# Feed-forward batch by batch, the next batch's cross attention placed inside it

**Profile.** How to read it: one execution, slowest core, us unless ns; L and a number is a source line. 1 busy time by engine, 2 the same in 40 slices (tenths; PEclk the granted TensorE clock), 3 DMA queues, 4 the chain that set the end, 5 groups by cost and what they waited for, 6 DMA issues and landing times.

```text
span 1481.4 us, 22169 instructions
## 1 busy us (share of the span) xinstructions
PE 1253.0 (85%) x7384; PEld 1035.7 (70%) x7384; DVE 709.5 (48%) x1228; ACT 577.0 (39%) x1010; POOL 661.7 (45%) x416
## 2 busy tenths in 40 slices
PE   5546627887999999999953778799999999999998
PEld 2236617766788878888742556688888888888886
DVE  5369996395444444444437997442222222222222
ACT  1446622434576666677642433231211122121111
POOL 0089923324666766576637772122323132231311
PEclk9878975699999999999985888899999999999999
DMA  7088620321799998898957561201101010100002
GB/s 240 21 253 245 182 72 1 114 72 50 227 290 299 292 284 274 285 289 270 274 190 225 158 198 42 85 1 43 39 5 43 0 42 0 42 0 0 0 29 86
DMA packets 90437, 194.96 MB, mean 132 GB/s; under 512 B 13200, under 2 KB 29584, under 8 KB 90384
## 3 DMA queue, kind: packets, MB, share of 16 engines
q1 hardware_dynamic: 77744, 152.83, 32.0%
q0 software_dynamic: 12640, 41.43, 9.6%
HBM read 160.67 MB, written 33.55 MB: 131 GB/s over the span
## 4 chain that ended last, share of the span: by engine, by line
PE 60%; DVE 7%; DMA 4%; POOL 4%; issue 3%; ACT 1%; SPq 1%; DVEq 0%; ACTq 0%; POOLq 0%
PE pB L1528 9%; PE pB L1529 8%; PE pB L1530 8%; PE pA L1528 4%; PE pA L1529 4%; PE pA L1530 4%; PE pA L1669 3%; DMA xr<-Xt,rowtok 3%; POOL G L741 2%; PE pD L1700 2%; DVE X L1382 2%; PE pD L1530 2%; PE pC L1530 2%; PE pC L1529 2%; PE pD L1529 2%
## 5 line engine op out<-in xcount | busy, mean ns | idle before, releaser
L767 POOL TENSOR_TENSOR fh_lo<-fh,fh_hi 128x512 fp32r<-128x512 f32 x64 | 81.6, 1297 | 400.0 <-ACT fh_hi L1021 400.0
L693 POOL TENSOR_TENSOR gu_lo<-gu_raw,gu_hi 128x1536 fp32r<-128x1536 f32 x49 | 171.1, 3493 | 136.4 <-ACT gu_hi L885 136.4
L1487 DVE TENSOR_TENSOR fh<-fsg,pB 128x512 f32<-128x512 f32 x64 | 44.0, 688 | 321.6 <-ACT fsg L1017 321.6
L1017 ACT ACTIVATE fsg<-pA 128x512 f32<-128x512 f32 x64 | 38.4, 600 | 404.7 <-PE pB L1530 404.7
L1528 PE MATMUL pB<-gu_hi,x_hi 128*128 128x384 f32 x440 | 161.5, 367 | 4.2 <-DVE x_lo L1295 4.2
L1529 PE MATMUL pB<-gu_lo,x_hi 128*128 128x384 f32 x440 | 151.4, 344 | 0.0
L1530 PE MATMUL pB<-gu_hi,x_lo 128*128 128x384 f32 x440 | 151.3, 344 | 0.0
L1295 DVE TENSOR_TENSOR x_lo<-pA,x_hi 128x512 fp32r<-128x512 f32 x110 | 75.8, 690 | 131.2 <-ACT x_hi L897 131.1
L713 POOL DMA_INDIRECT xr<-Xt,rowtok x94 | 97.4, 1037 | 21.2 <-issue 16.9
L1528 PE MATMUL pA<-f_hi,w_hi 128*128 128x512 f32 x256 | 100.4, 392 | 0.0
L1529 PE MATMUL pA<-f_lo,w_hi 128*128 128x512 f32 x256 | 100.1, 391 | 0.0
(11 more groups left out here) (279 smaller groups left out, 3094.5 us busy)
## 6 DMA issues: line engine op xcount, KB each, us to landing
gu_raw<-gate_upT SPq DMA_DIRECT2D x49, 768.0 KB
Ys<-yo SPq DMA_DIRECT2D x94, 256.0 KB, 4.7
Mb<-M_dram SPq DMA_DIRECT2D x8, 2048.0 KB, 11.9
dn_raw<-downT SPq DMA_DIRECT2D x98, 128.0 KB
dn_raw<-downT SPq DMA_DIRECT2D x49, 192.0 KB
X<-x SPq DMA_DIRECT2D x4, 1024.0 KB, 12.1
ctxTb<-ctxT SPq DMA_DIRECT2D x4, 1024.0 KB, 13.3
cx<-ctx SPq DMA_DIRECT2D x16, 256.0 KB, 6.2
```

Of the source, the lines that this page charges most:

```text
L693: pool.tensor_tensor(gu_lo[:, p], gu_raw[:, p], gu_hi[:, p].bitcast(F32), ALU.subtract).then_inc(gw_lo, 1)
L767: pool.tensor_tensor(fh_lo[:, k % 2, j], fh[:, j], fh_hi[:, k % 2, j].bitcast(F32), ALU.subtract).then_inc(fh_lo_ready, 1)
```

**Old kernel.**

| what | value |
|---|---|
| time, median of 3 runs (lowest, highest) | 1483.0 us (1480.04, 1487.82) |
| profiled execution: its own time, its span | 1483.12 us, 1481.4 us |
| busy: TensorE, VectorE, GpSimd, ScalarE | 1253.0, 709.5, 661.7, 577.0 us |
| mean granted TensorE clock | 0.919 |
| TensorE busy in 760 to 800 us | 4.31 of 40 us |
| TensorE busy in 840 to 860, 880 to 900, 920 to 940 us | 9.49, 10.21, 12.61 of 20 us |
| TensorE busy in 1060 to 1480 us, granted clock | 415.94 of 420 us, 1.00 |

**Computes.**

```python
# x: (4, 512, 512), ctx_2048: (4, 512, 512), hidden size 2048
x = x + xattn0(layernorm(x), ctx, ctx)        # gated linear attention
x = x + experts(layernorm(x))                 # routed (top 4 of 16) + shared
# second layer, on one batch b of (n=512 tokens, m=512 features)
def xattn1(Q, K, V):
    s = sigmoid(einsum('bdn,bdm->bnm', Q, K) / sqrt(512))
    return einsum('bvn,bnm->bvm', V, s)
def ffn1(x, w_gate, w_up, w_down):
    return (silu(x @ w_gate.T) * (x @ w_up.T)) @ w_down.T
x = x + xattn1(layernorm(x), ctx, ctx)
x = x + ffn1(layernorm(x))
```

**Patch.** The feed-forward runs over the batches and, within a batch, over the 8 blocks; unit v is batch v // 8, block v % 8. Each unit loads and splits its own weights, in two buffers, gate and up apart from down. The cross attention of batch b+1 is spread over the 8 units of batch b: one tile of 128 tokens is gathered in each of blocks 0 to 3 and combined one block later; scores are made in block 5, the output in block 6, the norm and turn for the feed-forward in block 7. These products use the four banks of the down product. Batch 0's attention stays ahead of the feed-forward and is taken tile by tile; its splits of keys, values and first weight block, and their loads, move into the last steps of the expert stage. The barrier behind the attention stage is gone, and all loops of this part are unrolled.

```diff
+            def load_gu(v):
+                blk, p = v % NBLK, v % 2
+                if v >= 2:
+                    sp.wait_ge(fgu, HCB * (v - 1))
+                sp.dma_start(wgu_raw[:, p, 0], w_gateT[blk]).then_inc(wgu_loaded[p], 16)
+                sp.dma_start(wgu_raw[:, p, 1], w_upT[blk]).then_inc(wgu_loaded[p], 16)
...
+                    load_gu(0)
+                    load_dn(0)
...
+            load_gu(1)
+            load_dn(1)
...
-            def load_block(i, p):
-                blk = 2 * i + p
-                sp.wait_ge(fw_hi, done(blk - 2))
-                sp.wait_ge(fw_lo, done(blk - 2))
-                for m, w in enumerate((w_gateT, w_upT, w_downT)):
-                    sp.dma_start(w_raw[p][:, m], w[bass.ds(blk, 1)].rearrange("o p f -> p (o f)")).then_inc(fw_loaded[p], 16)
...
+            for v in range(UNITS):
+                b, blk, nb = unit(v)
+                if blk == 0 and nb < B:
+                    sp.wait_ge(s_done, KC * nb)
+                    load_k(nb)
+                    sp.wait_ge(o_done, CPB * nb)
+                    load_v(nb)
+                if v + 2 < UNITS:
+                    load_gu(v + 2)
+                if v >= 1 and v + 1 < UNITS:
+                    load_dn(v + 1)
+                if blk == 0 and b >= 1:
+                    store_out(b - 1)
...
+            def wgu_split(v):
+                p = v % 2
+                pool.wait_ge(wgu_hi_made, v + 1)
+                pool.tensor_tensor(wgu_lo[:, p], wgu_raw[:, p], wgu_hi[:, p].bitcast(F32), ALU.subtract).then_inc(wgu_lo_made, 1)
+
+            def wdn_split(v):
+                p = v % 2
+                pool.wait_ge(wdn_hi_made, v + 1)
+                pool.tensor_tensor(wdn_lo[:, p], wdn_raw[:, p], wdn_hi[:, p].bitcast(F32), ALU.subtract).then_inc(wdn_lo_made, 1)
...
-            def w_split(i, m):
-                p, blk = m % 2, 2 * i + m
-                pool.wait_ge(fw_hi, done(blk))
-                pool.tensor_tensor(w_lo[p][:, :, :], w_raw[p][:, :, :], w_hi[p][:, :, :].bitcast(F32), ALU.subtract).then_inc(fw_lo, 1)
...
+            for t in range(CPB):
+                gather(t)
+            for v in range(UNITS):
+                b, blk, nb = unit(v)
+                if v + 1 < UNITS:
+                    wgu_split(v + 1)
+                if v >= 1:
+                    wdn_split(v)
+                if nb < B and blk < CPB:
+                    gather(CPB * nb + blk)
+                if nb < B and blk == 4:
+                    k_split(nb)
+                if nb < B and blk == 5:
+                    v_split(nb)
+                h_split(v)
...
+                if not looped and k == 3:
+                    k_split(0)
+                if not looped and k == 4:
+                    v_split(0)
             h_split(0, HALVES - 1)
+            wgu_split(0)
             y_keep(0, HALVES - 2, True)
             y_keep(0, HALVES - 1, True)
+            wdn_split(0)
...
+            def gated(v):
                 for j in range(HCB):
-                    act.wait_ge(fgu, done(HCB * v + j))
-                    act.wait_ge(fh_ready, done(HCB * v + j - 2))
+                    act.wait_ge(fgu, HCB * v + j + 1)
+                    if v >= 1:
+                        act.wait_ge(fh_lo_ready, HCB * (v - 1) + j + 1)
...
+            for v in range(UNITS):
+                b, blk, nb = unit(v)
+                if nb < B and blk == 5:
+                    q_split(nb)
+                if v + 1 < UNITS:
+                    wgu_split(v + 1)
+                if v >= 1:
+                    wdn_split(v)
+                gated(v)
+                if nb < B:
+                    if blk == 0:
+                        k_split(nb)
+                        v_split(nb)
+                    if blk == 4:
+                        std_x(nb)
+                    if blk == 5:
+                        for n in range(KC):
+                            s_gate(nb, n, tbank(n))
+                    if blk == 6:
+                        std_f(nb)
+                    if blk == 7:
+                        f_split(nb)
...
+            for v in range(UNITS):
+                b, blk, nb = unit(v)
+                if nb < B:
+                    if blk in range(1, CPB + 1):
+                        tiles = range(CPB * nb + blk - 1, CPB * nb + blk)
+                        combine(tiles)
+                        stats_x(tiles)
+                    if blk == CPB:
+                        measure(nb)
+                    if blk == 5:
+                        queries(nb)
+                    if blk == 7:
+                        norm_f(nb)
+                gate_f(v)
+                if nb < B:
+                    if blk == 5:
+                        for n in range(KC):
+                            s_rest(nb, n)
+                    if blk == 6:
+                        for i in range(CPB):
+                            add_x(nb, i, tbank(i))
+                        for i in range(CPB):
+                            stats_f(nb, i)
+                        measure_f(nb)
+                    if blk == 7:
+                        f_split(nb)
+                if v >= 1:
+                    add_f(v - 1)
+            add_f(UNITS - 1)
 
 
         @block.tensor
...
+            def pieces(v):
+                b, blk, nb = unit(v)
+                if nb == B or blk < 5:
+                    return
+                pe.wait_ge(fadd, CPB * (v - 1))
+                if blk == 5:
+                    for n in range(KC):
+                        s_of(nb, n, tbank(n))
+                if blk == 6:
+                    for i in range(CPB):
+                        o_of(nb, i, tbank(i))
+                if blk == 7:
+                    f_turn(nb)
...
+            def down_f(v):
+                q, p = v % 2, v % 2
+                pe.wait_ge(fh_lo_ready, HCB * (v + 1))
+                pe.wait_ge(wdn_lo_made, v + 1)
                 for tt in range(CPB):
-                    pe.wait_ge(fadd, done(4 * v + tt - 4, 4))
+                    if v >= 1:
+                        pe.wait_ge(fadd, CPB * (v - 1) + tt + 1)
+                    if v + 1 < UNITS:
+                        pieces_kept(v + 1, tt)
...
+            for v in range(UNITS):
+                gate_up_f(v)
+                pieces(v)
+                if v >= 1:
+                    down_f(v - 1)
+            down_f(UNITS - 1)
```

More of the change, by code:

```diff
@@ L11 @@
 from contextlib import ExitStack, contextmanager
-from itertools import chain
 import concourse.bass as bass
@@ L270, in build @@
[L270 to L287, removed]
+        k_hi = a4("k_hi", [P, CPB, E], F32R)
+        v_hi = a4("v_hi", [P, KC, S], F32R)
+        wgu_hi = a4("wgu_hi", [P, 2, 2, KC * BLK], F32R)
+        wgu_raw = Arena(nc, a4.at)("wgu_raw", [P, 2, 2, KC * BLK])
+        wgu_lo = a4("wgu_lo", [P, 2, 2, KC * BLK], F32R)
+        wdn_hi = a4("wdn_hi", [P, 2, HCB * E], F32R)
@@ new lines, in build @@
+        wdn_raw = Arena(nc, a4.at)("wdn_raw", [P, 2, HCB * E])
+        wdn_lo = a4("wdn_lo", [P, 2, HCB * E], F32R)
+        assert a4.at <= a2.at, (a4.at, a2.at)
+        r1_hi = a4.at + 4 * KC * 512
+        r_hi = a4("r_hi", [P, 2, KC, 512], F32R)
+        r1_lo = a4.at + 4 * KC * 512
+        r_lo = a4("r_lo", [P, 2, KC, 512], F32R)
+        s_hi = a4("s_hi", [P, KC, E], F32R)
+        sf = Arena(nc, a4.at)("sf", [P, KC, E])
+        s_lo = a4("s_lo", [P, KC, E], F32R)
+        first_g = [Arena(nc, r1_hi)("g2", [P, TOPK, E]), Arena(nc, r1_lo)("g3", [P, TOPK, E])]
@@ L290, in build @@
+        G = a4("G", [P, 2, TOPK, E])
+        qf = a4("qf", [P, CPB, E])
+        xn4 = qf
+        fsg = a4("fsg", [P, HCB, 512])
+        fh_hi = a4("fh_hi", [P, 2, HCB, 512], F32R)
+        fh_lo = a4("fh_lo", [P, 2, HCB, 512], F32R)
+        a5 = Arena(nc, max(a3.at, a4.at))
+        k_raw = Arena(nc, a5.at)("k_raw", [P, CPB, E])
+        k_lo = a5("k_lo", [P, CPB, E], F32R)
+        v_raw = Arena(nc, a5.at)("v_raw", [P, KC, S])
+        v_lo = a5("v_lo", [P, KC, S], F32R)
         sp_note, pool_note, act_note, dve_note = sem("sp_note"), sem("pool_note"), sem("act_note"), sem("dve_note")
@@ L291, in build @@
         dve_step, act_step, pool_step = sem("dve_step"), sem("act_step"), sem("pool_step")
-        stage_done = [sem(f"stage_done{k}") for k in range(6)]
+        stage_done = [sem(f"stage_done{k}") for k in range(4)]
         x_loaded = [sem(f"x_loaded{b}") for b in range(B)]
@@ L325, in build @@
         ys_written = [sem(f"ys_written{q}") for q in range(2)]
-        g_loaded = [sem(f"g_loaded{i}") for i in range(CPB)]
+        g_loaded = [sem(f"g_loaded{i}") for i in range(4)]
         g_used, k_loaded, v_loaded = sem("g_used"), sem("k_loaded"), sem("v_loaded")
@@ L421, in weights_loaded, with unit, q_measured, f_measured @@
             return 80 * (i + m // 2 + 1 - skipped)
[L425 to L445, removed]
+        def unit(v):
+            return v // NBLK, v % NBLK, v // NBLK + 1
+        def q_measured(b, i=CPB - 1):
```

(257 more changed lines are left out.)

289 lines of the change are left out of this document (82 added, 207 removed).

**Predicted.** TensorE was taken to bound the feed-forward: start near 828, 522 us for 32 units and 76 for attention inside give 1426; 4 for sums and store make 1430, 10 of waits 1440 us, range 1422 to 1470.

**After the run.** New time over old: 0.9733, so faster.

| | before | after |
|---|---|---|
| median (lowest, highest), same chip | 1481.52 us (1478.58, 1487.82), 4 runs | 1442.70 us (1440.95, 1444.53), 4 runs |
| span of the profiled execution | 1481.4 us | 1440.7 us |
| last turn (transposition) of expert rows on TensorE | 754.45 us | 756.29 us |
| first feed-forward matmul | 948.67 us | 828.39 us |
| from there to the end | 532.7 us | 612.3 us |

The ratio of the times is 0.9733, 95% interval 0.9698 to 0.9768: 2.7% faster. The table splits the span's difference of -40.7 us: +1.8 in the expert stage, -122.1 from its last turn to the feed-forward (194.2 us before, 72.1 after), +79.6 in the feed-forward, which now holds the attention of batches 1 to 3.

A forecast was written before the change was run, and what follows sets the result against it.

The forecast's parts named there:

- The feed-forward starts near 828 us: Batch 0's exposed attention: last combine near 799, then 4, about 18 and about 6 us until the feed-forward starts near 828.
- near 799: Batch 0's attention ahead of the feed-forward: its last combine still ends near 799 us.
- the 18 us allowed: Batch 0's last tile, after normalising: its matmuls, the sigmoids and the second product take about 18 us.
- Attention inside costs 76 us of TensorE: Feed-forward: batches 1 to 3 add 96 matmuls (21.8 us) and turns (about 3.7 us) each, together 76 us.
- a turn, counted at 3.7 us: Attention inside the feed-forward: turns of each of three batches take about 3.7 us on TensorE.
- Splitting the weights 32 times fits GpSimd: Feed-forward units: 32 weight splits instead of 8; GpSimd needs about 14.5 us a unit against TensorE's 16.3, barely fitting.
- stretched combines make TensorE wait: Feed-forward: VectorE's combines stretch beside GpSimd's rests (7.59 us seen before), so some units make TensorE wait.
- 10 us for all waits: Allowance of 10 us for stretched combines, waits at the attention pieces and loads added to the expert tail.
- The loads and splits in the expert tail: End of the expert stage: added loads share the 10 us allowance; the splits got no term.
- The way to be slower: Feed-forward: GpSimd and stretched combines limit, 4 us more per unit, 128 us on top, near 1560; slower had chance 0.05.

**Why the prediction was right.**

Forecast were 1440 us within 1422 to 1470; measured were 1442.7, against 1481.5 before.

The main cause, shown: the attention of batches 1 to 3 is prepared while TensorE multiplies for the feed-forward, so that its matmuls and turns and about 10 us of waits are left to pay. The stretch from the last turn of expert rows to the first feed-forward matmul fell by 122.1 us (194.2 to 72.1), and the feed-forward grew by 79.6. With that attention done as one piece in the last block of each batch, and the rest as changed, the kernel took 1554.1 us, and the feed-forward was 117.3 us longer (729.6 against 612.3); TensorE stood 101.1 us in three waits for split queries and 14.5 us in three waits for normalised rows. Going batch by batch is thus no gain by itself: done in one piece it was 5.2% slower than the kernel before, whose attention stage at least prepares one batch beside the other. What taking batch 0 tile by tile, the missing barrier and the unrolled loops add by themselves was not measured.

Step by step:

- *The feed-forward starts near 828 us.* It started at 828.39. The parts were off in both directions: the last combine ended at 801.6 us, not near 799, because each tile's norm now stands between two combines on VectorE (5.2 us from one combine to the next); the products behind it took less than the 18 us allowed, 16.4 us from the last tile's split (805.1) to the last output matmul (821.6), and sums, norm, turn and split took 6.8 us instead of 6. That these errors cancel to within 1 us is luck.
- *Attention inside costs 76 us of TensorE, 65 of them matmuls.* The feed-forward grew from 532.7 to 612.3 us, by 79.6. With the attention's matmuls doubled it grew by 62.2 us more for 288 matmuls, so their price is their TensorE time, with at most 3 us of slack. The 76 us were a little high and the agreement is in part luck: a turn, counted at 3.7 us, took 1.9 us inside the feed-forward. Of the 79.6 us, 65 are matmuls, 10.0 are waits and 1.9 are a turn, since the feed-forward before already held two of the three; the rest, under 3 us, wasn't taken apart. The 10 us of waits were forecast apart. Time at the lower clock was in no term: TensorE ran at 1.2 GHz (granted clock 0.50) for the first 5.3 us of the feed-forward and for 3.4 us behind one wait, about 4 us by an estimate from starts of matmuls 0.43 instead of 0.23 us apart.
- *Splitting the weights 32 times fits GpSimd, and stretched combines make TensorE wait; 10 us for all waits.* TensorE was idle for 10.0 of the 599 us from 829 to 1428. With nearly all of the weights' rests left out of GpSimd's work, the feed-forward was 7.7 us shorter and this idle time 4.9 us: so much do the rests cost here, 5.1 us of it in waits; ScalarE's rounding and the loads were still there in that run. The mechanism was named rightly. The waits that went were for the gate of a unit, three of the four behind a batch's fourth combine, which took 12.6 to 13.5 us while GpSimd made the rests of weights and keys one after the other. Of the stretch, 66.9 us on VectorE (48 combine steps in 108.1 us against 41.2), about a ninth reached the end, because the gate of a unit is needed only when the gate product of the next one begins.
- *The loads and splits in the expert tail.* The loads were given a part of the 10 us, the splits no term of their own. With the loads kept in the tail and the splits put back behind the barrier the gathers began 14.9 us behind the last turn, and before the change 14.7, so the loads show no delay. With the splits in the tail as well, the last expert rows were stored later and the gathers began after 17.7 us, but with them put back the feed-forward began only 1.6 us earlier (70.5 us behind the last turn against 72.1), and the two times, 0.9716 and 0.9733 of the kernel before, are not apart. Whether the splits there cost anything in the end is open. That moving them saves the 8 us that they take on VectorE is refuted: behind the barrier they fill the time in which VectorE would otherwise wait for the first gathered rows (8.1 us in the changed kernel).

The way to be slower, GpSimd as the limit with 4 us more in each unit, did not come about: GpSimd waited 141.4 us for rounded weights in the feed-forward. It was near only in the blocks with gathers, where GpSimd was busy 18.6 and 18.7 of 20 us (860 to 880 and 880 to 900 us).

Most of the stretched time is that of the combine, which has two operands in SBUF. The combine (rows, sums) took 2252 ns a step beside GpSimd's subtractions and 859 without most of them; the sum of the down product, which reads one operand from PSUM, took 685 ns beside them and 687 without. The Trainium skill, SBUF — State Buffer, section "Who interferes with whom", says that a VectorE instruction with two SBUF inputs contends with a GpSimd instruction that reads SBUF, and one with at most one SBUF input outside the two-port modes does not. The trace agrees for both.

**What to carry to other kernels.**

When a stage is a chain of small steps with TensorE idle and the next one keeps TensorE full, look for an order in which the chain for the next part runs beside the matmuls of this part: what is left is the chain's own TensorE time, which can be summed from rows beforehand, and here 10 us of waits. Reordering the loops is only the means; done without spreading the chain it cost 5% here. Repeated side work (weights split four times as often) was cheap here, with GpSimd's sum per unit below TensorE's, but place steps with two SBUF operands on VectorE away from GpSimd's long ones, or give their results slack: here three of the four waits for the gate came where three of GpSimd's subtractions stood in a row.

**What the runs showed of the hardware.**

A VectorE combine of four steps, 3.1 us alone, took 12.56 us while GpSimd ran 4.61, 2.85 and 5.05 us of subtractions one after the other: it was held for nearly the whole series, not only for the one operation that it met. Two operands in SBUF are not the only case: the normalisation, which reads one (`tensor_scalar`), was held as well, 2008 ns each in the norm ahead of the turn against 545 ns for the same line in batch 0's chain, where GpSimd made no rests. From the kernel after, 770 to 826 us:

```profile
L1104 DVE TENSOR_SCALAR qf<-X,mv,rstd 128x512 f32<-128x512 f32 x4 | 2.1, 545 | 0.1
```

It goes the other way as well. With the splits of the first weights put back on VectorE beside the gathers, three indirect gathers on GpSimd took 1.90 to 2.36 us each while VectorE ran subtractions of two SBUF operands of 2.28 us; where VectorE stood idle a gather took 0.95 us. In the kernel before, two gathers beside its two subtractions of that size took 2.37 and 1.90 us.
